# Low-rank halves side by side, another order of a block's first products, and the second normalisation's rows split as rows and turned by DMA

**Trace summary.** The page is one execution under the profiler, slowest core; times in us unless marked ns, Lnnn a source line. Parts: engine busy times, 40 slices in busy tenths (PEclk is TensorE's granted clock), DMA queues, the critical chain, the costliest instruction groups (busy, mean ns, idle before and its releaser), DMA issues.

```text
span 2420.6 us, 49657 instructions
## 1 busy us (share of the span) xinstructions
PE 2351.2 (97%) x15265; PEld 1263.2 (52%) x15564; DVE 1795.5 (74%) x3028; ACT 1443.7 (60%) x2475; POOL 1517.6 (63%) x1304
## 2 busy tenths in 40 slices
PE   6999999999999999999999999999999999999996
PEld 3544444444555555555555555555555555555553
DVE  8677664656777777777777777777777777777777
ACT  6355433224766666666666666666666666666663
POOL 3344335675777776676666666777766666666653
PEclk9999999999999999999999999999999999999998
DMA  8001010001322222222222222222222222222233
GB/s 261 20 26 30 23 30 1 26 17 45 80 62 68 69 64 66 63 67 60 60 65 64 64 64 60 60 68 64 68 64 66 66 63 60 61 63 64 65 89 122
DMA packets 347493, 151.18 MB, mean 62 GB/s; under 512 B 296096, under 2 KB 317600, under 8 KB 346944
## 3 DMA queue, kind: packets, MB, share of 16 engines
q1 hardware_dynamic: 345344, 146.52, 24.6%
q10 hardware_dynamic: 2112, 4.19, 0.5%
HBM read 75.13 MB, written 8.40 MB: 35 GB/s over the span
## 4 chain that ended last, share of the span: by engine, by line
PE 92%; DVE 4%; issue 2%; ACT 1%; SPq 0%; DMA 0%; DVEq 0%; POOL 0%; ACTq 0%; POOLq 0%
PE bank L2066 46%; PE bank L2058 26%; PE bank L1235 6%; PE bank L746 4%; PE bank L1289 3%; PE bank L831 3%; PE bank L817 1%; PE bank L278 0%; DVE s L708 0%; DVE stats L245 0%; PE bank L803 0%; DVE xnT_lo L290 0%; PE bank L805 0%; DVE region L245 0%; DVE u L698 0%
## 5 line engine op out<-in xcount | busy, mean ns | idle before, releaser
L2066 PE MATMUL bank<-xnT_hi,w_lo 128*128 128x512 f16 x1024 | 388.1, 379 | 6.6
L1920 DVE TENSOR_TENSOR y_sum<-bank,y_sum 128x512 f32<-128x512 f32 x488 | 328.3, 683 | 89.3 <-PE bank L2058 89.3
L2058 PE MATMUL bank<-ow_hi,x_sb 128*128 128x512 f16 x1024 | 387.2, 379 | 5.9 <-DVE x_sb L1911 2.2
L1552 POOL TENSOR_TENSOR region<-region 128x512 bf16<-128x512 f32 x128 | 162.2, 1267 | 365.8 <-ACT region L1675 365.8
L2066 PE MATMUL bank<-xnT_hi,w_hi 128*128 128x512 f16 x1024 | 388.1, 379 | 1.8 <-DVE region L1850 1.4
L2066 PE MATMUL bank<-xnT_lo,w_hi 128*128 128x512 bf16 x898 | 340.3, 379 | 0.0
L2066 PE MATMUL bank<-xsum_hi,w_lo 128*128 128x512 f16 x768 | 291.1, 379 | 5.0
L2066 PE MATMUL bank<-xsum_hi,w_hi 128*128 128x512 f16 x768 | 291.1, 379 | 0.5 <-ACT gate L1646 0.3
L905 POOL TENSOR_TENSOR w_lo<-w_stage,w_hi 128x1792 bf16<-128x1792 f32 x64 | 229.8, 3591 | 77.8 <-ACT w_hi L901 77.6
L2066 PE MATMUL bank<-xsum_lo,w_hi 128*128 128x512 bf16 x673 | 255.1, 379 | 0.0
L1646 ACT ACTIVATE region<-bank 128x512 f32<-128x512 f32 x256 | 152.7, 597 | 157.9 <-PE bank L2066 157.9
(11 more groups left out here) (258 smaller groups left out, 5860.4 us busy)
## 6 DMA issues: line engine op xcount, KB each, us to landing
w_stage<-proj_w_dram SPq DMA_DIRECT2D x128, 256.0 KB, 2.8
ow_stage<-out_w_dram SPq DMA_DIRECT2D x32, 256.5 KB, 2.7
w_stage<-w_dram SPq DMA_DIRECT2D x24, 224.0 KB, 2.6
x_spill<-x_sb SPq DMA_DIRECT2D x4, 1024.0 KB, 4.0
x_sb<-x_dram SPq DMA_DIRECT2D x3, 1024.0 KB, 11.3
region<-gate_q_dram SPq DMA_DIRECT2D x5, 512.0 KB, 9.9
region<-up_q_dram SPq DMA_DIRECT2D x5, 512.0 KB, 9.3
region<-down_q_dram SPq DMA_DIRECT2D x5, 512.0 KB, 4.6
```

The costliest lines, as they stand in the source:

```text
L1552: nc.gpsimd.tensor_tensor(k_lo[:, b, half(n)], k_f[:, half(n)], k_hi[:, b, half(n)], ALU.subtract).then_inc(k_lo_done, 1)
L1920: nc.vector.tensor_tensor(yt, bank[C_BANK[n % 2]][:], yt, ALU.add).then_inc(y_done, 1)
L2058: mm = nc.tensor.matmul(out, w, a, start=start and n == 0, stop=stop and n == len(pairs) - 1)
L2066: mm = nc.tensor.matmul(out[:], w, a, start=n == 0 and not onto, stop=n == len(pairs) - 1, skip_group_check=onto)
```

**Timings so far.**

- Time, median of 3 runs: 2422.1 us (2421.44 to 2422.92)
- The profiled execution's own time: 2422.42 us
- Its span in the profile: 2420.6 us
- TensorE matmuls busy: 2351.2 us (97%)
- VectorE busy: 1795.5 us (74%)
- GpSimd busy: 1517.6 us (63%)
- ScalarE busy: 1443.7 us (60%)
- Share of TensorE in the chain that ended last: 92%
- Mean granted TensorE clock: 0.995 of full speed

**Computes.**

```python
def _qlinear(x, q, scale, A, Bm):                       # R = 32
    w = (q.astype(jnp.float32) - Q_ZERO) * (scale * Q_STEP)[:, None]
    y = jnp.einsum('bsh,oh->bso', x, w)
    return y + LR_SCALE * (x @ A @ Bm)
g = _qlinear(x, gate_q, gate_scale, gate_A, gate_B)     # 512 -> 1376
u = _qlinear(x, up_q, up_scale, up_A, up_B)
h = jax.nn.silu(g) * u
return _qlinear(h, down_q, down_scale, down_A, down_B)  # 1376 -> 512
...
xn = _layernorm(x, axis=-1)
x = x + _L0_attn_ref(xn, ...) + _L0_ffn_ref(xn, ...)
xn = _layernorm(x, axis=-1)
x = x + _L1_attn_ref(xn, ...) + _L1_ffn_ref(xn, ...)
```

**Change tried.**

- The low-rank weights A, times 64, are kept as their high half and their rest side by side (both float16), so that one matmul on 64 columns a term gives both products. The first products take 8 matmuls for 12, the down product's low-rank part 22 for 33. Each stack of low-rank activations has four quarters of 32 rows (the product with the high half of A in float16, the product with the rest of A, the first one once more, and what its rounding left), and B has the same four quarters. ScalarE writes three of the quarters in two instructions, one of them new.
- In the loop a block begins with the low-rank products, up 0, gate 0 and gate 1 before the first low-rank products with B. VectorE scales the main part of the next output rows before it adds the low-rank part of the ones before.
- For the second normalisation the rows are scaled, split into halves as rows (ScalarE and VectorE, one tile each at steps 5 to 8), and turned by two DMA transposes a tile, issued by the queue that also loads the second layer's weights. TensorE has no transposes there any more. In the second layer's first block it is the same, at steps 2, 4, 6 and 7, with one buffer.

```diff
-R3 = 3 * RANK
+A2 = 2 * RANK
+A_SCALE = 64.0
...
+class TurnedNorm(Norm):
+
+
+
+    def landed(self, tiles):
+        return 32 * tiles
+
+    def act_rows(self, act, g, i):
+        at, n = self.slot(g, i), g * TPB + i
+        if i == 0:
+            act.wait_ge(self.step, (g + 1) * self.STEPS)
+        if i >= len(self.xns):
+            act.wait_ge(self.lo_done, n + 1 - len(self.xns))
+        self.nc.scalar.activation(self.xns[i % len(self.xns)], self.row_tile(g, i), ACT.Identity,
+                                  scale=self.small[:, 5, at:at + 1], bias=self.small[:, 6, at:at + 1]).then_inc(self.xn_done, 1)
+
+    def act_hi(self, act, g, i):
+        n, hi = g * TPB + i, self.pairs[i % len(self.pairs)][0]
+        act.wait_ge(self.xn_done, n + 1)
+        if i >= len(self.pairs):
+            act.wait_ge(self.xT_done, self.landed(n + 1 - len(self.pairs)))
+        self.nc.scalar.activation(hi, self.xns[i % len(self.xns)], ACT.Copy).then_inc(self.hi_done, 1)
+
+    def dve_lo(self, dve, g, i):
+        hi, lo = self.pairs[i % len(self.pairs)]
+        dve.wait_ge(self.hi_done, g * TPB + i + 1)
+        self.nc.vector.tensor_tensor(lo, self.xns[i % len(self.xns)], hi, ALU.subtract).then_inc(self.lo_done, 1)
+
+    def sp_turn(self, sp, g, i, turns):
+
+        n = g * TPB + i
+        hold(sp, self.lo_done, n + 1, turns)
+        if i >= 1 or isinstance(g, int):
+            hold(sp, self.xT_done, self.landed(n), turns)
+        for dst, src in zip((self.hi, self.lo), self.pairs[i % len(self.pairs)]):
+            sp.dma_start_transpose(dst[:, :, ds(n * P, P)], src).then_inc(self.xT_done, 16)
...
-    GU_COLS = KT * 4 * RANK
-    A_COLS = GU_COLS + OT0 * R3
+    GU_COLS = KT * 2 * A2
+    A_COLS = GU_COLS + OT0 * A2
     w0 = dict(
         gate=sb("w0_gate", [P, KT, INT0P], F16), up=sb("w0_up", [P, KT, INT0P], F16), down=sb("w0_down", [P, OT0, D], F16),
 
-        A_hi=sb("w0_A_hi", [P, A_COLS], F16), A_lo=sb("w0_A_lo", [P, A_COLS], BF16),
+        A=sb("w0_A", [P, A_COLS], F16),
...
-    norm1.xn = prob[:].rearrange("p t d e -> p (t d e)").rearrange("p (a b) -> p a b", a=2)
+    prob_rows = prob[:].rearrange("p t d e -> p (t d e)")
+    norm1.xns = [prob_rows[:, i * D:(i + 1) * D] for i in range(2)]
+    norm1.pairs = [(sb(f"xn1_hi{i}", [P, D], F16)[:], sb(f"xn1_lo{i}", [P, D], BF16)[:]) for i in range(2)]
...
-        view = staged(len(chunks), cols, R3)
-        chunks.append(("B", [(view[c * RANK:(c + 1) * RANK, :], t[name + "_B"]) for c in range(3)], slice(at, at + cols)))
+        view = staged(len(chunks), cols)
+        chunks.append(("B", [(view[c * RANK:(c + 1) * RANK, :], t[name + "_B"]) for c in range(4)], slice(at, at + cols)))
...
-    A_READY = add_A(("gate", "gate", "up", "up"), 0, KT)
+    A_READY = add_A(("gate", "up"), 0, KT)
...
-    stack = [sb("xa_gate", [R3, BLK], F16), sb("xa_up", [P, BLK], F16), sb("xa_down", [R3, BLK], F16)]
-    stack_rows = [(slice(0, 2 * RANK), slice(0, RANK), slice(2 * RANK, R3)),
-                  (slice(2 * RANK, P), slice(2 * RANK, R3), slice(RANK, 2 * RANK)),
-                  (slice(0, R3), slice(2 * RANK, R3), slice(2 * RANK, R3))]
+    stack = [sb(name, [P, BLK], F16) for name in ("xa_gate", "xa_up", "xa_down")]
+
+    def rows(main, low, again, rest):
+        return dict(main=main, low=low, again=again, rest=rest, own=slice(main.start, low.stop))
+
+    QUARTERS = [slice(n * RANK, (n + 1) * RANK) for n in range(P // RANK)]
+    stack_rows = [rows(*QUARTERS), rows(*QUARTERS[2:], *QUARTERS[:2]), rows(*QUARTERS)]
...
-    STATS1_AT, TILES1_AT = 3, {5: (0, 1), 7: (2, 3)}
+    STATS1_AT, TILES1_AT = 3, {5: (0,), 6: (1,), 7: (2,), 8: (3,)}
...
+                if c >= W1_PER_BLK - TPB + 1:
+                    norm1.sp_turn(sp, j - 1, c - (W1_PER_BLK - TPB + 1), sp_turns)
+            norm1.sp_turn(sp, j - 1, TPB - 1, sp_turns)
...
-            rows = stack_rows[i][0]
-            nc.scalar.activation(stack[i][rows], bank[b][rows], ACT.Copy, scale=LR).then_inc(stack_hi, 1)
+            own, main, again = (stack_rows[i][part] for part in ("own", "main", "again"))
+            nc.scalar.activation(stack[i][own], bank[b][own], ACT.Copy, scale=LR).then_inc(stack_hi, 1)
+            wait(act, stack_hi, 6 * j + 2 * i + 1)
+            nc.scalar.activation(stack[i][again], stack[i][main], ACT.Copy).then_inc(stack_hi, 1)
...
-                for tile in tiles:
-                    n.act_hi(act, *tile)
+                if n is norm:
+                    for tile in tiles:
+                        n.act_hi(act, *tile)
...
                     nc.scalar.activation(s[:, (o - 1) % 2, :], g[:, (o - 1) % 2, :], ACT.Silu).then_inc(s_done, 1)
+                if n is norm1:
+                    for tile in tiles:
+                        n.act_hi(act, *tile)
...
+                if n is norm1:
+                    for tile in tiles:
+                        n.dve_lo(dve, *tile)
...
+            def scaled_main(i):
+                wait(dve, dm_done, TPB * j + i + 1)
+                if i >= 2:
+                    dve.wait_ge(x_done, TPB * j + i - 1)
+                nc.vector.tensor_tensor(scaled[:, i % 2, :], bank[OUT_MAIN[i % 2]][:], w0["down_scale"][:],
+                                        ALU.mult).then_inc(scaled_done, 1)
+
+            scaled_main(0)
             for i in range(TPB):
+                if i + 1 < TPB:
+                    scaled_main(i + 1)
...
-                wait(dve, dm_done, n)
-                nc.vector.tensor_tensor(scaled[:, i % 2, :], bank[OUT_MAIN[i % 2]][:], w0["down_scale"][:],
-                                        ALU.mult).then_inc(scaled_done, 1)
...
-            split_products(bank[XA][:], [p for k in range(KT) for p in passes(
-                Ah[:, k * P:(k + 1) * P], Al[:, k * P:(k + 1) * P], xh[k], xl[k])]).then_inc(xa_done, 1)
-            for o in range(OT0):
-                rows = slice(o * P, (o + 1) * P)
+            split_products(bank[XA][:], [(A[:, k * P:(k + 1) * P], a) for k in range(KT)
+                                         for a in (xh[k], xl[k])]).then_inc(xa_done, 1)
+
+            def gate_main(o):
...
+            def up_main(o):
                 if first and o % 2 == 0:
                     pe.wait_ge(chunk_done, UP_READY[o // 2])
                 wait(pe, us_done, upto(j, o - 2))
-                split_products(bank[2 + o % 2][:], [(w0["up"][:, k, rows], a) for k in range(KT)
+                split_products(bank[2 + o % 2][:], [(w0["up"][:, k, o * P:(o + 1) * P], a) for k in range(KT)
                                                     for a in (xh[k], xl[k])]).then_inc(um_done, 1)
-                if tiles:
+
+            for o in range(OT0):
+                rows = slice(o * P, (o + 1) * P)
+                n, _, tiles = inserted(j, o)
+                if first:
+                    gate_main(o)
+                    up_main(o)
+                elif o == 0:
+                    up_main(0)
+                    gate_main(0)
+                    gate_main(1)
+                else:
+                    if o >= 2:
+                        gate_main(o)
+                    up_main(o)
+                if first and tiles:
...
-                    A = slice(GU_COLS + o * R3, GU_COLS + (o + 1) * R3)
-                    for n, (w, a) in enumerate(passes(Ah[:, A], Al[:, A], h_hi[:, o, :], h_lo[:, o, :])):
-                        mm = nc.tensor.matmul(bank[HA][0:R3, :], w, a, start=(o == 0 and n == 0),
-                                              stop=(o == OT0 - 1 and n == 2))
+                    A_o = A[:, GU_COLS + o * A2:GU_COLS + (o + 1) * A2]
+                    for n, a in enumerate((h_hi, h_lo)):
+                        mm = nc.tensor.matmul(bank[HA][0:A2, :], A_o, a[:, o, :], start=(o == 0 and n == 0),
+                                              stop=(o == OT0 - 1 and n == 1))
...
-                nc.tensor.matmul(bank[OUT_LOW[i % 2]][:], stack[2][:, ts], w0["B"][0:R3, 2 * INT0P:],
+                nc.tensor.matmul(bank[OUT_LOW[i % 2]][:], stack[2][:, ts], w0["B"][:, 2 * INT0P:],
...
-    norm = Norm(nc, lambda name: norm1.sems[name], "", norm1.stats, norm1.mv, norm1.small, True, place([P, 2, D]), (7, 2),
-                bank, x_sb, xnT_hi, xnT_lo, ident)
+    norm = TurnedNorm(nc, lambda name: norm1.sems[name], "", norm1.stats, norm1.mv, norm1.small, True, None, (7, 2),
+                      bank, x_sb, xnT_hi, xnT_lo, ident)
+    norm.xns, norm.pairs = [place([P, D])], [(place([P, D], F16), place([P, D], BF16))]
...
-    TILES_AT = {o: (o - 3,) for o in range(3, 3 + TPB)}
+    TILES_AT = {2: (0,), 4: (1,), 6: (2,), 7: (3,)}
...
+        for i in range(TPB):
+            norm.sp_turn(sp, LAST, i, sp_turns)
...
-                    for i in tiles:
-                        pe.wait_ge(rw_done, 1)
-                        norm.pe_turn(pe, LAST, i)
-
+
+            pe.wait_ge(norm.xT_done, norm.landed(TPB * LAST if isinstance(j, int) else NT))
```

(75 more changed lines are left out.)

7 lines of the change are left out of this document (1 added, 6 removed).

**Predicted.** TensorE was taken to bound the first layer. Savings of 21.6 us (loop), 3.2 us (first block) and 4.5 us (second layer's first block) sum to 29.3 us, less 1.5 us: 2394 us, between 2387 and 2405 us.

**Effect.** The edit saved 0.81% of the run time.

| | before | after |
|---|---|---|
| Time, median | 2422.29 us (2421.44 to 2422.92, 4 runs) | 2401.99 us (2400.10 to 2406.29, 4 runs) |
| Ratio after / before | | 0.9919, 95% interval 0.9907 to 0.9932 |
| The profiled execution's own time | 2422.42 us | 2400.93 us |
| Its span | 2420.6 us | 2399.1 us |
| TensorE matmuls busy | 2351.2 us (97%) | 2333.5 us (97%) |

The change is 20.3 us faster, 0.8%. The windows view of the kernel after cuts at the first matmul of each block. The first two lines are the first two passes of the loop, the third is the second layer's first block. They answer to the earlier trace rows. Columns: length, PE, PEld, DVE, ACT, POOL (instructions), PEclk, DMA share, GB/s.

The account below looks back on a forecast made before the run.

Parts of the forecast that it names:

- The rival: Loop blocks, follow-up runs: VectorE sets the pace and work put back fills TensorE's gaps; 2409.4 us (turns), 2407 us (third matmul).
- The loop saves 7.2 us a block.: First layer's loop: fewer matmuls, no transposes and less TensorE idle time save 7.2 us a block, 21.6 us in three.
- the matmuls' 3.2 us: Loop block: 4 of 12 first products and 11 of 33 down products go, 15 x 0.216 = 3.2 us.
- The transposes' 2.0 us: Loop block: TensorE's transposes go, one turn of 0.66 us and three of 0.44 us, 2.0 us.
- the idle time: Loop block: the new order saves 2.0 us of TensorE's 2.46 us idle, mostly waits for scaled output and first row tile.
- The forecast gave back 1.5 us: Deduction from the summed saving: VectorE's moments and factors lie close behind TensorE's low-rank product in each block, 1.5 us.
- The first block gains its 15 matmuls, 3.2 us.: Peeled first block, held up by VectorE until 70 us: it gains the 15 matmuls alone, 3.2 us.
- The second layer's first block loses 4.5 us.: Second layer's feed-forward: without turns, the first block loses most of its excess, 61.3 us against 56.6 us, so 4.5 us.
- The turns are hidden in the loop.: Loop: DMA transposes, two a tile, landing after 2.4 us, should be hidden by steps of about 3.9 us.
- The feared way to a slower kernel: DMA turns not hidden: twelve each hold TensorE for 5 us, about 2454 us; chance for slower 0.03.
- ScalarE's added copies fit in its idle time.: ScalarE: the three added copies and the rows' halves fit in its idle time.

**Why the prediction was right, and which of its terms were not.**

The kernel became 20.3 us faster (2422.29 to 2401.99 us, ratio 0.9919, interval 0.9907 to 0.9932). The forecast was 28 us faster, 2394 us, in a range from 2387 to 2405 us. The direction and the mechanism held. The sum was too high by 8 us, because three of its terms were too large.

**The main cause.** TensorE bounds the first layer, so what leaves its queue leaves the time. In a loop block of 76.9 us the change took 15 matmuls of 0.216 us (3.2 us), 1.8 us of transposes and 0.9 us of gaps out, 5.98 us in all, and there are three such blocks. The matmuls, the turns and TensorE's order were each undone alone. With a third matmul a term put back, a loop block took 2.45 us more and the kernel 7.2 us more (2409.18 us). With the turns back on TensorE a block took 2.25 us more, the second layer's first block 2.4 us, and the kernel 11.6 us (2413.58 us). With TensorE's old order of the first products a block took 1.75 us more and the kernel 7.0 us (2408.95 us). The three add up to 6.45 us a block for 5.98 us measured. They are not independent, as each opens or fills waits while the others stay: the old order alone makes TensorE wait 1.98 us for the stacks, a wait that the kernel before did not have. VectorE's new order was not undone. The rival, that VectorE with 56.5 us of work in 70.9 us had become the bound, falls: more than half of any work put back on TensorE showed in the block (2.45 of 3.24 us, and the turns' 1.8 us in full).

**"The loop saves 7.2 us a block."** It saved 5.98 us. Of the 5.2 us of work, the matmuls' 3.2 us were right. The transposes' 2.0 us were 1.8 us by the pitch, since the 0.66 us counted for the first turn hold 0.16 us in which the next matmul already runs. The step that missed is the idle time: 2.0 us of 2.46 us were to go, and 0.9 us went. Counted over the pitch, the waits for the scaled output (1.6 us) and for the first row tile (0.9 us) did go, but new gaps came: the stacks at the block's start (0.4 us), an up tile behind VectorE's moments and factors (0.4 us), the last low half before the down product (0.3 us), and the four changes between weights of 64 and of 128 columns (0.36 us). The first three end with VectorE. The fourth comes with the narrower weights, and the forecast had no term for it. The forecast gave back 1.5 us for the waits in all; the loop missed 3.7 us in three blocks.

**"The first block gains its 15 matmuls, 3.2 us."** It gained 0.2 us. This term was wrong in two ways. Up to 72 us this block goes at VectorE's pace, so the 4 matmuls saved at its start could not count, though the forecast itself said that VectorE holds it up. Only the 11 of the down product could, 2.4 us: from the end of VectorE's stretch to the loop the block took 38.10 us for 40.05 us, 1.95 us less (the 0.4 us that is missing is again four changes of the weights' width). And this was spent on a transfer that the forecast left out: VectorE's stretch ended at 72.28 us for 70.50 us, 1.8 us later. The fourth quarter of the stacks needs a fourth load of B for gate and up, 176 KB each, and VectorE's products on B started at 20.17 us, after the last of eight loads, for 17.51 us with six. With six loads and a memset alone VectorE's stretch ended at 70.17 us, the loop started at 108.27 us for 110.38 us, and the second layer 2.4 us earlier. So the loads account for the stretch's delay, to the roughness of single executions: with eight loads and the same work the loop started anywhere from 109.76 to 111.74 us.

**"The second layer's first block loses 4.5 us."** It lost 2.4 us (60.18 to 57.75 us) in the profiled execution. In three kernels with this block unchanged and one edit elsewhere it took 56.7, 59.5 and 60.0 us (in the last two the granted clock also fell in it, mean 0.97), so the gain there lay between 0.1 and 3.5 us. The turns on TensorE and their waits went, but there is one buffer for the halves of a row tile there. So a tile's halves wait until the tile before is turned, 2.5 us of issue on the queue and at least 1.2 us more to the landing of the second transpose, and through ScalarE and VectorE TensorE waited 2.0 us for the last low half (1.0 to 2.9 us in the other three). With a second set of buffers the block took 55.6 us, 4.6 us less than before. That is the size of the forecast term, but in part by luck: the forecast subtracted stretches that were not cut where the blocks start (61.3 and 56.6 us). Cut there, the two blocks of the kernel before took 60.2 and 57.1 us, 3.1 us apart.

**"The turns are hidden in the loop."** They are. A turn of both halves takes about 4 us from the ready low half to the landing (the queue needs 1.2 us to issue each transpose, and a transpose lands 2.4 us after its issue began), which is one step of 3.9 us, and two buffers give another step. No wait of TensorE in the loop ends with a transpose. The feared way to a slower kernel (twelve turns that hold TensorE for 5 us each, 2454 us) did not come about in the loop, but the same wait did in the second layer, at 2 us, where the second buffer was missing.

**"ScalarE's added copies fit in its idle time."** Yes. At the block's start ScalarE had written all four parts of the gate and up stacks by 185.8 us, and TensorE waited until 188.58 us for VectorE, which was still at the output rows of the block before.

Summed by the trace: 0.2 us in the first block, 17.9 us in the loop and 2.4 us in the second layer's first block are 20.5 us, for 20.3 us of the times. The forecast had 3.2, 20.1 (with what it gave back) and 4.5 us.

**What to carry to other kernels.**

Split the saving of an engine that bounds a stage into work and waits: work comes back in full, but waits are replaced by the next ones in line, here by those of an engine that was busy for 69% of the block before and 80% after, and only 0.9 of 2.5 us came. Narrower weights saved whole matmuls, but each change of width left a gap of 0.09 us. Follow a new layout back to what fills it: one more quarter of a weight stack cost no matmul on TensorE and about 2 us of loads at the one place where a load stood on the path. A DMA turn needs a buffer for each tile that is made while it runs: at about 4 us a turn, two buffers hid it and one did not.

**What the runs showed of the hardware.**

**VectorE and GpSimd.** VectorE's row additions take 0.69 us in the kernel before (median of 16). In the kernel after, the second of the four in each block of the loop takes 2.5 us, and it lies under a GpSimd operation of 2.35 us. The timelines of both engines after (start us, us, engine, line):

```profile
178.13 2.35 POOL L579 TENSOR_TENSOR prob<-prob,qkv 128x1024 f32<-128x1024 f32 x1 [11.68 <-DVE den L787]
```

```profile
178.51 2.52 DVE L803 TENSOR_TENSOR x_sb<-x_sb,s 128x512 f32 x1
```

Before, VectorE stood idle for 1.8 us while GpSimd did the same operation, so the collision cost nothing; the new order of the scaled rows moved a row addition under it. The last row addition before the stacks (start 185.71 us) takes 1.38 us in the same way, beside GpSimd's own row additions from 185.49 us; before it took 0.79 us. From the first of them to the stacks VectorE has hardly any idle time, so these delays are likely the 0.4 us that TensorE waits at the block's start. The last low half, for which TensorE waits 0.3 us, is such a case too, and in the second layer's first block the low half behind TensorE's wait of 2.0 us took 1.76 us beside a GpSimd operation:

```profile
233.11 1.92 POOL L573 TENSOR_TENSOR prob<-qkv 128x1024 f32 x1
```

```profile
233.18 2.40 DVE L757 TENSOR_TENSOR h_lo<-s,h_hi 128x512 bf16<-128x512 f32 x1 [0.94 <-POOL h_hi L592]
```

This one took 2.41 us in the kernel before as well, but there TensorE still had longer work in front of it and did not wait. No run took a collision away, so their shares stay open. The Trainium skill's page "SBUF — State Buffer", section "SBUF: two separate sides", says that VectorE and GpSimd share a pair of ports as an exclusive lock, held by whichever starts first for its whole instruction, and that this also holds for a VectorE operation with two inputs in SBUF against a GpSimd operation that reads SBUF. By that rule, the trace agrees: the addition, whose two inputs both lie in SBUF, began under the GpSimd operation and ended at 181.03 us, 0.55 us after it, and the low half ended 0.55 us after its GpSimd operation too.

**A change of the weights' width on TensorE.** In the kernel after, each change between weights of 128 columns and of 64 columns, either way, puts 0.31 us between the starts of two matmuls of 512 columns for 0.216 us. It is 0.08 to 0.10 us over the pitch in all 16 places of the first layer, and the same four places in a block have it in the kernel with the third matmul. In the kernel before, changes between 128 and 96 columns have none of it (0.21 to 0.22 us). No run changed the width alone.

**TensorE's granted clock behind very short matmuls.** In the second layer a block without disturbance takes 57.0 us, and some take 58.6 us. The windows view of the kernel before shows where:

```profile
520.00:523.00 3.00, 3.00 (x51) 2.21 (x50) 2.14 (x5) 2.21 (x4) 2.84 (x5) 1.00 0.01 3
523.00:526.00 3.00, 2.90 (x10) 1.20 (x11) 0.85 (x5) 1.20 (x2) 3.00 (x4) 0.58 0.00 0
```

and the same of the kernel after:

```profile
443.00:446.00 3.00, 2.90 (x50) 2.31 (x50) 3.00 (x1) 0.60 (x1) 3.00 (x1) 0.97 0.00 0
446.00:449.00 3.00, 2.93 (x7) 1.06 (x7) 1.92 (x8) 2.71 (x4) 0.24 (x1) 0.50 0.53 158
```

The clock falls to its lower level (0.50, 1.2 of 2.4 GHz) for about 3 us right behind the 48 routing matmuls, which have 8 columns each and start 0.02 to 0.16 us apart. In the busy row TensorE is full (2.90 to 3.00 of 3.00 us) while it runs them. The kernels with and without the change have this in some of the feed-forward's blocks and not in others, each time for 1.6 us: one block in the profile before and one in that after, three in that of the kernel with two sets of buffers. The Trainium skill's page "TensorE: Matmul & The Clock Gate", section "What's actually happening", says that a gate lowers the clock by how busy the array has lately been. The trace agrees as far as the order goes: the clock fell behind the very short matmuls here, and behind the wait of 1.98 us in the kernel with TensorE's old order. The profile's busy row, full during the short matmuls, would not have told the first. Such falls are as large as the differences between these kernels' medians that the trace tells and the times don't (1 to 2 us), which is why those were read from single blocks.
